# Last stage of a fused attention and expert kernel: the residual added on VectorE and one more chunk in flight; value projections of the later quads as three half-precision products

## The diff under test

Last stage: TensorE's first product is now `z1`; the residual goes into the bank for tiles 0 and 1 only (256 columns), and for tiles 2 and 3 VectorE adds it while it scales: a `scalar_tensor_tensor` with `zin` and `Y` as its two tensors in place of a `tensor_scalar`. POOL takes the power of chunk `c-2` (not `c-1`) after `z1(c)`, and ScalarE the output of chunk `c-3` (not `c-2`) after `z0a(c)`; VectorE's order stays.

Attention: for quads 1 to 15 each value product in float32 becomes three in half precision, from `x16` and the new `v16` (the halves of `Wvg`, made once at the start by one ScalarE and one VectorE instruction). ScalarE scales back by 1/UP when it empties the bank. The high half of a quad's input is now written once the values, not the queries, of the quad before have been computed. The buffers `xh` and `xl` of the experts move into memory that the attention no longer uses.

```diff
+        v16 = sb("v16", [P, 2, YW], FP16)
...
-        xh, xl = (sb(n, [P, HBUFS, NT], FP16) for n in ("xh", "xl"))
...
+        xh, xl = (halves[:, rows_at + n * HBUFS * NT: ...] ...)
@@ POOL, last stage
-            for c in range(CHUNKS + 1):
+            for c in range(CHUNKS + 2):
...
-                g = c - 1
+                g = c - 2
@@ ScalarE, split_of, parts 2 and 3
-                    nc.scalar.copy(v_nat..., both[:, :, 0:D]...)
-                    nc.scalar.copy(Y[...], both[:, :, D:YW]).then_inc(v_done, 1)
+                    nc.scalar.mul(v_nat..., both[:, :, 0:D]..., 1 / UP if g else 1.0)
+                    nc.scalar.mul(Y[...], both[:, :, D:YW], 1 / UP if g else 1.0).then_inc(v_done, 1)
@@ ScalarE, weights_high and x_high
+                act.wait_ge(setup_rd, 2)
+                nc.scalar.mul(v16[:, 0, :], Wvg[:, :], UP / XUP).then_inc(w16_hi, 1)
...
-                    act.wait_ge(q_full, g)
+                    act.wait_ge(v_full, 2 * g)
@@ ScalarE, last stage
-            for c in range(CHUNKS + 2):
+            for c in range(CHUNKS + 3):
...
-                g = c - 2
+                g = c - 3
@@ VectorE, weights_low
+                dve.wait_ge(w16_hi, 3)
+                nc.vector.scalar_tensor_tensor(out=v16[:, 1, :], in0=Wvg[:, :], scalar=UP / XUP, in1=v16[:, 0, :],
+                                               op0=ALU.mult, op1=ALU.subtract).then_inc(w16_lo, 1)
@@ VectorE, last stage
-                        last = nc.vector.tensor_scalar(zin[:, u, 0, n, :], zin[:, u, 0, n, :], wts[:, c * CH + n, 0:1], None, ALU.mult)
+                        last = nc.vector.scalar_tensor_tensor(out=zin[:, u, 0, n, :], in0=zin[:, u, 0, n, :], scalar=wts[:, c * CH + n, 0:1],
+                                                              in1=Y[:, c * CH + n, 0:D], op0=ALU.mult, op1=ALU.add)
@@ TensorE, projections, parts 2 and 3
-                        last = nc.tensor.matmul(pC[:, 256 * m:256 * m + YW], x_at[...], Wvg[:, :], start=True, stop=True, ...)
+                        if g:
+                            pe.wait_ge(w16_lo, 3)
+                            nc.tensor.matmul(o, x16[:, 0, at], v16[:, 0, :], start=True, stop=False, ...)
+                            nc.tensor.matmul(o, x16[:, 0, at], v16[:, 1, :], start=False, stop=False, ...)
+                            last = nc.tensor.matmul(o, x16[:, 1, at], v16[:, 0, :], start=False, stop=True, ...)
@@ TensorE, last stage
-                nc.tensor.matmul(total(c), ident[:, :], Y[:, c * CH:(c + 1) * CH, 0:D], start=True, stop=False)
                 reach(pe, z1_done, c + 1)
-                nc.tensor.matmul(total(c), ident[:, :], zin[:, u, 1, :, :], start=False, stop=False)
+                nc.tensor.matmul(total(c), ident[:, :], zin[:, u, 1, :, :], start=True, stop=False, skip_group_check=True)
+                nc.tensor.matmul(total(c)[:, 0:ZA * D], ident[:, :], Y[:, c * CH:c * CH + ZA, 0:D], start=False, stop=False, skip_group_check=True)
```

More of the change, by code:

```diff
@@ L224, in build @@
         Hh, Hl = (halves[:, n * HBUFS * FC * NT:(n + 1) * HBUFS * FC * NT].rearrange("p (b c t) -> p b c t", b=HBUFS, c=FC) for n in range(2))
+        rows_at = 2 * HBUFS * FC * NT
+        xh, xl = (halves[:, rows_at + n * HBUFS * NT:rows_at + (n + 1) * HBUFS * NT].rearrange("p (b t) -> p b t", b=HBUFS) for n in range(2))
         before_combine = taken[0]
@@ L702, in split_of @@
                     both = pC[:, :].rearrange("p (n c) -> p n c", n=2)
-                    nc.scalar.copy(v_nat[:, p, n:n + 2, :].rearrange("p n (h c) -> p n h c", c=VW)[:, :, :, 0:HD], both[:, :, 0:D].rearrange("p n (h d) -> p n h d", d=HD))
-                    nc.scalar.copy(Y[:, g * QT + n:g * QT + n + 2, D:YW], both[:, :, D:YW]).then_inc(v_done, 1)
+                    nc.scalar.mul(v_nat[:, p, n:n + 2, :].rearrange("p n (h c) -> p n h c", c=VW)[:, :, :, 0:HD], both[:, :, 0:D].rearrange("p n (h d) -> p n h d", d=HD), 1 / UP if g else 1.0)
+                    nc.scalar.mul(Y[:, g * QT + n:g * QT + n + 2, D:YW], both[:, :, D:YW], 1 / UP if g else 1.0).then_inc(v_done, 1)
             def weights_high():
@@ L1204, in projections @@
                     for m in range(2):
-                        last = nc.tensor.matmul(pC[:, 256 * m:256 * m + YW], x_at[:, (n + m) * P:(n + m + 1) * P], Wvg[:, :], start=True, stop=True, skip_group_check=True)
+                        o, at = pC[:, 256 * m:256 * m + YW], slice((n + m) * P, (n + m + 1) * P)
+                        if g:
+                            pe.wait_ge(w16_lo, 3)
+                            nc.tensor.matmul(o, x16[:, 0, at], v16[:, 0, :], start=True, stop=False, skip_group_check=True)
+                            nc.tensor.matmul(o, x16[:, 0, at], v16[:, 1, :], start=False, stop=False, skip_group_check=True)
+                            last = nc.tensor.matmul(o, x16[:, 1, at], v16[:, 0, :], start=False, stop=True, skip_group_check=True)
+                        else:
+                            last = nc.tensor.matmul(o, x_at[:, at], Wvg[:, :], start=True, stop=True, skip_group_check=True)
                     last.then_inc(v_full, 1)
@@ L1374, in _ @@
                 reach(pe, yout_done, c - 3)
-                nc.tensor.matmul(total(c), ident[:, :], Y[:, c * CH:(c + 1) * CH, 0:D], start=True, stop=False)
                 reach(pe, z1_done, c + 1)
-                nc.tensor.matmul(total(c), ident[:, :], zin[:, u, 1, :, :], start=False, stop=False)
+                nc.tensor.matmul(total(c), ident[:, :], zin[:, u, 1, :, :], start=True, stop=False, skip_group_check=True)
+                nc.tensor.matmul(total(c)[:, 0:ZA * D], ident[:, :], Y[:, c * CH:c * CH + ZA, 0:D], start=False, stop=False, skip_group_check=True)
                 reach(pe, z0a_done, c + 1)
                 reach(pe, z0b_done, c + 1)
-                nc.tensor.matmul(total(c), ident[:, :], zin[:, u, 0, :, :], start=False, stop=True).then_inc(sum_full, 1)
+                nc.tensor.matmul(total(c), ident[:, :], zin[:, u, 0, :, :], start=False, stop=True, skip_group_check=True).then_inc(sum_full, 1)
 def constants():
```

## The computation

```python
x = LN(x + attention(x))         # 16 heads of 8, window of 32 keys, causal
logits = x @ gate_w              # 8 experts, the best 2 chosen
top_w, top_idx = top_k(logits, 2); top_w = softmax(top_w)
h = gelu(x @ w1[e] + b1[e]);  y_e = h @ w2[e] + b2[e]
x = LN(x + sum over the two chosen e of top_w * y_e)
```

## The kernel as it stood

| | before |
|---|---|
| median of 3 runs | 759.72 us (759.15 to 766.87) |
| profiled execution, own time | 757.98 us |
| its span | 756.2 us |
| TensorE clock granted, mean over the span | 0.936 of full |
| TensorE busy | 605.1 us, 80% of the span |
| VectorE busy | 505.0 us, 67% |
| ScalarE busy | 391.3 us, 52% |
| POOL busy | 349.7 us, 46% |

### Profiler output for the unedited kernel

One profiled execution on the slowest core, in us unless ns is written; L12 is line 12 of the kernel. 1 busy time (PEld: TensorE's weight loads), 2 busy tenths in 40 slices (PEclk: granted clock), 3 DMA queues, 4 the chain that ended last, 5 costly groups with the idle time before them and its releaser, 6 DMA issues.

```text
span 756.2 us, 26507 instructions
## 1 busy us (share of the span) xinstructions
PE 605.1 (80%) x10228; PEld 436.7 (58%) x10228; DVE 505.0 (67%) x1574; ACT 391.3 (52%) x935; POOL 349.7 (46%) x364
## 2 busy tenths in 40 slices
PE   5889988888887888877772598888888888884895
PEld 3556655555555655544551487777777777783332
DVE  8668767767777757755647477667767676762664
ACT  3556645555655655534330464565555555552476
POOL 9101334434434434354436055554555555665574
PEclk9999999999999999968875699999999999997898
DMA  3986666776766666644212676666666666641794
GB/s 95 129 169 139 160 138 138 153 127 123 145 140 146 143 113 130 134 96 98 64 57 71 222 259 212 220 233 209 236 205 238 208 235 209 229 144 35 254 273 120
DMA packets 126818, 121.90 MB, mean 161 GB/s; under 512 B 46865, under 2 KB 105300, under 8 KB 126694
## 3 DMA queue, kind: packets, MB, share of 16 engines
q1 hardware_dynamic: 116374, 102.28, 52.0%
q0 software_dynamic: 8640, 17.06, 7.8%
q10 hardware_dynamic: 1680, 0.87, 0.5%
HBM read 40.68 MB, written 28.12 MB: 91 GB/s over the span
## 4 chain that ended last, share of the span: by engine, by line
PE 66%; issue 16%; DVE 5%; POOL 4%; DMA 3%; ACT 2%; SPq 2%; another core or an unknown queue 1%; ACTq 0%; POOLq 0%; DVEq 0%
PE pO L1367 13%; PE pT L1254 8%; PE pO L1273 8%; PE pT L1353 6%; PE pS L1353 6%; PE pS L1244 5%; PE pS L1260 4%; PE pC L1205 3%; PE pM L1284 2%; POOL area L654 2%; POOL area L660 2%; PE pC L1173 1%; DVE nmax L892 1%; PE pC L1174 1%; DMA xT<-xT_in_dram 1%
## 5 line engine op out<-in xcount | busy, mean ns | idle before, releaser
L645 POOL DMA_INDIRECT zs<-PT,dst x142 | 148.0, 1042 | 131.4 <-ACT PT L794 97.2
L621 POOL DMA_INDIRECT xs<-Y,pos x128 | 126.0, 984 | 172.5 <-PE pS L1244 124.1
L1367 PE MATMUL pO<-area,Q 128*128 128x128 f16 x1704 | 120.1, 220 | 28.5 <-issue 27.7
L734 ACT COPY PT<-pT 128x512 f32<-128x512 f32 x128 | 74.9, 586 | 104.7 <-PE pT L1254 98.5
L1367 PEld LDWEIGHTS pO<-area,Q 128*128 128x128 f16 x1704 | 103.0, 98 | 39.3 <-issue 37.5
L1273 PEld LDWEIGHTS pO<-VB,PT 128*32 128x32 f32 x4096 | 58.5, 114 | 79.8 <-issue 76.4
L1273 PE MATMUL pO<-VB,PT 128*32 128x18 f32 x4096 | 79.3, 190 | 30.7 <-issue 27.8
L892 DVE TENSOR_REDUCE nmax<-pS 128x8 bf16<-128x512 f32 x128 | 87.4, 683 | 7.8 <-PE pS L1244 7.6
L1254 PE MATMUL pT<-ident,E 128*128 128x128 f32 x512 | 89.7, 301 | 0.0
L1130 DVE SCALAR_TENSOR_TENSOR Q<-VB,Q 128x1024 f16<-128x1024 f32 x71 | 87.0, 1225 | 2.4
L1128 DVE TENSOR_SCALAR Q<-VB 128x1024 f16<-128x1024 f32 x71 | 54.2, 763 | 48.9 <-ACT VB L805 46.1
(11 more groups left out here) (201 smaller groups left out, 1091.0 us busy)
## 6 DMA issues: line engine op xcount, KB each, us to landing
area<-wall SPq DMA_DIRECT2D x71, 546.0 KB
E<-xs SPq DMA_DIRECT2D x71, 132.0 KB
VB<-vwin SPq DMA_DIRECT2D x64, 144.0 KB
area<-zs SPq DMA_DIRECT2D x16, 512.0 KB, 4.3
area<-k_nat SPq DMA_DIRECT2D x90, 64.0 KB
Q<-q_nat SPq DMA_DIRECT2D x45, 128.0 KB
vwin<-v_nat SPq DMA_DIRECT2D x32, 144.0 KB
xT<-xT_in_dram SPq DMA_DIRECT2D x16, 256.0 KB
```

The lines of the kernel that those rows point to most:

```text
L621: nc.gpsimd.indirect_dma_start(xs, bass.IndirectOffsetOnAxis(ap=pos[:, c, t:t + 1], axis=0), Y[:, t, 0:ROW], None).then_inc(rows_out[t % B ...
L645: nc.gpsimd.indirect_dma_start(zs, bass.IndirectOffsetOnAxis(ap=dst[:, u, n:n + 1], axis=0), zrow[:, v, n, :], None, bounds_check=TOPK * T ...
L1367: last = nc.tensor.matmul(o, hp[:, v, c, n * P:(n + 1) * P], wts2[:, part, c, :], start=False, stop=(c == FC - 1 and part == 0 and hp is Hl))
```

## Expected

The prediction took a last-stage loop of waits through POOL, TensorE and VectorE, 2.87 us a chunk, as the bound. Gains 9.3 + 3.2 - 0.3 = 12.2 us took the 759.7 us median to 747.5; range 743 to 754.5.

## On the chip

The kernel now needs 1.4% less time.

| | before | after |
|---|---|---|
| median of 20 runs each, taken alternately | 760.36 us (758.01 to 766.87) | 752.69 us (745.18 to 758.73) |
| profiled execution, own time | 757.98 us | 755.03 us |
| its span | 756.2 us | 753.2 us |
| TensorE busy | 605.1 us, 80% | 591.3 us, 79% |

The ratio of after to before is 0.9864, with a 95% interval of 0.9839 to 0.9889: 10.3 us faster (8.4 to 12.2), where 12.2 were forecast. The ratio is taken over the fast executions, 17 of the 20 of after and all 20 of before; over all 40 the medians lie 7.7 us apart and the means 8.8. Executions of one kernel lie up to 13.6 us apart, so a single profile doesn't show the gain; stages have to be read from several.

What follows compares the result with a forecast made beforehand.

Steps and rivals of the forecast that it cites:

- The loop of waits: Last stage: POOL, TensorE and VectorE wait in a 5.7 us loop over two chunks, 2.87 us a chunk; skewed, 1.97.
- Rival 5: Last stage: the loop isn't the one read; only TensorE's shed work gains, 3 us, giving 754; chance 0.05.
- 2.2 us a chunk: Last stage after the change: TensorE's 2.15 us and a little more, instead of 2.87; bounds 2.15 and 2.5.
- The "little" above 2.15: Last stage: the addition that makes 2.15 into 2.2 us a chunk, for four nearly full engines waiting on each other.
- `z0b` at +0.1 a pair: Last stage, VectorE: the scaling pair, 0.48 us before, gets 0.1 us longer with two tensors; bounds 0 and 0.15.
- rival 1: Last stage: POOL's power blocks VectorE's `z0b` at their port; up to 4.2 us a chunk, total 775; chance 0.05.
- The transfers: Last stage: loads and stores may fill the queue; 0 to 2.7 us lost, likeliest near 0.5, six chunks loaded ahead.
- rival 2: Last stage: the transfers bind at 2.5 us a chunk, gain 5.1 + 2.9, total 751.7; chance 0.2.
- The fill and the end: Last stage: chunk 0 full at 706.5 instead of 705.63, chunk 1 about 708.8 as before, drain the same 7.3 us.
- The value projections: Attention, TensorE: thirty parts, 0.22 us less each, 6.6 us if all passes; 3.2 us taken, bounds -1 and +6.6.
- rival 4: Attention: the value part gives nothing, since the stalls take it; total 750.7 to 751.7; chance 0.18.
- The start: Start of the kernel: one more ScalarE and one more VectorE instruction cost 0.2 to 0.5 us, 0.3 taken.

Runs made afterwards that it cites:

- e3: Kernel before with only the last stage's rounds shifted (POOL's power and ScalarE's output one round later): 750.15 us, ratio 0.9935.
- e4: Kernel before with only the last stage's residual for two of four tiles moved to VectorE, rounds unshifted: 757.07 us, ratio 1.0068.
- e9: Changed kernel with the last stage's epsilon added by a tensor_tensor that reads it from PSUM: 754.33 us, ratio 0.9914 to the kernel before.
- e10: Changed kernel run again without an edit, on the chip of the epsilon-from-PSUM run: 751.87 us, ratio 0.9888 to the kernel before.
- e11: Changed kernel with the buffer `v16` allocated behind all others: 747.36 us, ratio 0.9882 to the kernel before.
- e12: Changed kernel with value products of quads 1 to 4 in float32, half precision from quad 5 on: 743.54 us, ratio 0.9843 to the kernel before.
- e2: Kernel before with only the value projections' part of the change, last stage as before: 754.67 us, ratio 1.0003.

## Afterwards

### Why the prediction was right, and which term was not

**The loop of waits** was read rightly. e3 alone opens it and TensorE is full at once; e4 alone lengthens it by what it puts inside and by a slower power. In both the loop has the members named from the earlier trace rows. Rival 5 falls.

**2.2 us a chunk**: 2.20 measured. The "little" above 2.15 has a cause that I hadn't named: not four engines in general, but VectorE's epsilon waiting for the end of `z1`, which together with a power of 1.11 instead of 1.05 us makes POOL the slowest in the later chunks, by 0.08 us. e9 removes it.

**`z0b` at +0.1 a pair**: 0.60 instead of 0.48 us, inside 0 to 0.15. It ran at that length beside POOL's power (721.09 and 721.18 above), so rival 1 falls as priced: no chunk took 4.2 us. The Trainium skill, SBUF — State Buffer, section "Who interferes with whom", says that a VectorE instruction with two SBUF inputs contends with a GpSimd instruction that reads SBUF, that a `tensor_scalar` can contend too, in a mode that uses both ports, and that the one that issues second blocks until the first is done. For `z0b` beside the power the trace disagrees: the second scaling runs inside the power at the same 0.34 us as the first, and what shows is the power's 0.06 us more. For the epsilon, a `tensor_scalar`, beside `z1` it agrees: 389 ns instead of 170, ending 0.02 us behind POOL, and 161 as a `tensor_tensor` with one input in PSUM.

**The transfers** (rival 2) didn't bind: the loads landed after 4.9 us in the median instead of 4.3, at a DMA share of 0.85, and no load releases anything in the later chunks. Six chunks ahead were enough.

**The fill and the end**: the first product at 707.90 was 4.6 us before the sum of chunk 0 was full (4.65 forecast); chunk 1 came 7.2 us after it, 6.9 in before, so 0.3 lost. The drain took 753.2 - 745.9 = 7.3 us, as forecast. Together the last stage gained 9.0 us in the profiled execution, 9.95 in e10 (49.55 against 59.5), 9.3 forecast. The 9.95 are in part luck: 1.2 us of them are e10's clock, which was back sooner.

**The value projections** are the term that was mis-sized: 3.2 us forecast, 0 measured (1.0003, from -2.4 to +3.0 us), inside the stated bounds of -1 to +6.6. This is rival 4, at 0.18; its price, 750.7 to 751.7, stands 8.0 to 9.0 us under the 759.7 of the forecast, the measured gain is 10.3, or 7.7 by the medians. The mechanism given for it, more pairs of load and product among the stalls, isn't what did it: the late steps did gain 3.0 us, more than the 1.9 that the 3.2 leave for them. What ate it was in steps 4 to 12. I had counted a safe 0.22 us for each of six early parts, since the earlier trace rows shows them unbroken, 1.3 us in all. The products there are shorter on TensorE, and the steps around them became 4.1 us longer in the mean, longer than any without the value part in all seven profiles with it. Shown is that the loss isn't the addresses (e11), doesn't need the half-precision products (e12), and is the clock for less than half. Which of the other lines of the change causes it **stays open**. That the range held although this term came out at nothing is owed to its bounds and to the last stage, not to the mechanism behind the 3.2.

**The start**, 0.3 us: mark 0 came 1.7 us earlier in the mean of the five profiles of the table with half-precision values than in the four without (31.6 against 33.3), but steps 0 to 4 then took 22.4 us instead of 20.1, at a granted clock of 0.84 to 0.92 where the others have 1.00 (e3 0.92). Mark 4 is 0.6 us later, which the spread of single profiles hides. The rival written down for e2, a start at half clock, is seen in this clock, but the total doesn't show its 2 to 4 us (1.0003, at most 3.0 us more).

The sum was off by 1.9 us (4.5 by the medians), the value part's 3.2 being too high against a last stage between 0.3 less and 0.7 more; the range held.

### What to carry to other kernels

Find the members of a loop of waits and how many rounds it spans; one more round of skew divides it, but work moved into such a loop costs its length each time round, so one edit can be a gain after the skew and a loss before it (the residual took the stage from 3.5 us gained to 9.1, but alone lost 3.7). When a stage becomes engine-bound, look again at the tiny instructions that run beside another engine's large one: one that waits for its end decides the last few hundredths of a microsecond a round. Where TensorE's idle time is "issue", credit a half to two thirds of the busy time removed at most, and look at the queue of instructions before you blame the products.

### What was unexpected of the hardware

- Beside POOL's indirect transfers TensorE is idle for longer without a releaser: a step of the attention took 5.75 us with them and 4.80 without, at a DMA share of 0.69 and 0.67. Products of one column, 16 more in each step, cost 0.067 us apiece there.
- The stalls of over 1 us that all seven profiles with the value part have between 55 and 75 us end 1.2 to 1.7 us after a packet of the instruction queue q8 has landed; in after the granted clock was at 0.51 from 72 to 75 us, a microsecond behind the stall.
- A VectorE instruction of four columns took 389 ns instead of 170 when POOL's 512-column `tensor_tensor` was running, and 161 with one operand in PSUM; a 128-column one with two tensors in SBUF took 0.34 us, inside POOL's power of four columns too, which in turn took 1.11 us instead of 1.05.
